# Similarity products of a windowed attention stage as three f16 products with split operands

## The chip, the core and the metric

The kernel runs on one NeuronCore of a Trainium2 chip. The metric is device time in microseconds (us) of one execution; lower is better. The engines are PE (TensorE; PEld is its weight loads), DVE (VectorE), ACT (ScalarE), POOL (GpSimd) and SP (SyncE, which issues the transfers).

## What is computed

An input of 2 x 2048 tokens of 256 numbers goes through a layer norm, then through two branches whose outputs are added to it. The attention branch, cut to what matters:

```python
h = rmsnorm(x, gamma)
q, k, v = jnp.split(h @ w_qkv, 3, axis=-1)      # 16 heads of 64
q, k, v = fold(q), fold(k), fold(v)             # windows of 128 tokens
k = concatenate([pm_k, k]); v = concatenate([pm_v, v])   # 16 learned rows ahead: 144 keys
sim = einsum('bwhid,bwhjd->bwhij', q, k) * DIM_HEAD ** (-0.5)
attn = softmax(where(mask, sim, -inf))          # causal inside the window
out = einsum('bwhij,bwhjd->bwhid', attn, v) @ w_out
```

The other branch picks, for each token and each of 8 heads, 8 of 4096 experts by two top-8 searches over products with 64 keys and a top-8 over their sums, and adds their outputs.

## The kernel before, in words

The program has two blocks. The first one (lines 107 to 1280) does attention and the expert selection in 16 iterations (NI) of 256 tokens, which are two windows (W); the second one does the experts' products, and nothing in it is changed. All engines have their own instruction list, written out by hand in the order in which it runs; they are coupled by semaphores. The diff changes line numbers; those here are of the kernel before.

One iteration of the first block on PE (`body`, lines 1108 to 1259): eight products `qk0` to `qk7` (queries, then keys, each 256 wide and twelve matmuls in f16: high and low parts of operands as three products, `split3`), in the middle of them a projection of the iteration before (`wo1`), then values `v0`, `v1`, then eight groups n = 0 to 7 of four heads each (NG). Group n has its similarity products `qk(n)` (lines 1170 to 1186), the transposes of the probabilities (`transpose_probs`), and the product with the values (`pv`). `qk(n + 1)` is issued ahead of the transposes of group n; between groups stand `v2`, `v3`, the score products `sc0` to `sc3` for the experts, transposes of tables and of outputs, and the projection `wo0`. PSUM has two banks `aux` for all the outputs that are used once (list USES), two pairs of banks `sim`, one `ptb` and one `pvb`.

ACT (lines 584 to 724) empties the banks of `qk0` to `qk7` into `qT` and `kT` in f32 (line 608), for each group n does four exponentials (line 666: from `sim`, with `negmax` as bias), and copies the transposed probabilities from `ptb` to `probT` (line 702). DVE (lines 726 to 985) takes the row maxima of `sim` (`maxima`, line 888), normalises the outputs (line 906), and does the expert selection of the token blocks before (`choose`, lines 338 to 441), cut into pieces that are put between. In particular, after the addition of `wo1` (line 848) it works off the last pieces of one selection (lines 385 to 441) and the first three of the next (lines 338 and 345) ahead of `maxima(0)`. POOL (lines 550 to 582) does one small packing operation per two groups (`probpm`, line 577) and the seven small steps of the roots (`rr`, lines 555 to 567).

The similarity products of one group, before, in f32; each f32 matmul is two on PE. `rows` is one half of the 128 rows of the array, since a head has 64:

```python
for j in range(2):
    for par in range(2):
        c = 2 * (n % 4) + j
        rows = slice(par * DH, (par + 1) * DH)
        last = pe.matmul(sim[n % 2][:, par, j * KJ:(j + 1) * KJ],
                         qT[rows, c, w * P:(w + 1) * P], kT[rows, c, w, :], start=False, stop=(j == 1))
```

## Time and profile before

| | |
|---|---|
| median of three runs | 1728.94 us (1728.7 to 1729.83) |
| the profiled execution's own time | 1733.52 us |
| its span, first to last instruction | 1731.8 us |
| PE busy | 1670.6 us (96%) |
| DVE busy | 1468.5 us (85%) |
| ACT busy | 860.1 us (50%) |
| POOL busy | 95.1 us (5%) |
| mean granted TensorE clock | 0.987 of full speed |

The span is shorter than the time by 1.7 us, which lie around it. The first block takes about half of the span (to some 885 us); an iteration of it repeats nearly to the last 0.01 us, so that one iteration can be read for fifteen. All rows below from one iteration are of the one that begins at 409.4 us.

### The profile page before, as it was taken

The numbers are of one execution on the slowest core, as the hardware profiler recorded it, in microseconds if no ns is written. First come the engines' busy times: TensorE is split into PE (matmuls) and PEld (weight loads), VectorE is DVE, ScalarE is ACT, GpSimd is POOL, SyncE is SP. The second block draws the span as 40 slices with busy tenths as digits, with TensorE's granted clock in tenths as the row PEclk, the third lists the DMA queues.
The fourth block names the chain that finished last, engine by engine and source line by source line (L and its number), as shares of the span: only waits on it lengthen the run. The fifth ranks groups of instructions, "written<-read, shape, count | busy, mean of one in ns | idle before, by whom it ended". The sixth has DMA issues, their size and how long they took to land. (4 is left out here: it accounts for less than half of the span.)

```text
span 1731.8 us, 45388 instructions
## 1 busy us (share of the span) xinstructions
PE 1670.6 (96%) x16962; PEld 1410.6 (81%) x16962; DVE 1468.5 (85%) x4652; ACT 860.1 (50%) x2134; POOL 95.1 (5%) x224
## 2 busy tenths in 40 slices
PE   5999999999999999999986999999999999999999
PEld 5677777777877777777775889998988899998888
DVE  5488888888888888888867898999999999989996
ACT  2655566555566555666545444444444444444442
POOL 1000000000000000000004000000000000000000
PEclk9999999999999999999988999999999999999999
DMA  8011110111100111101300000000000000000000
GB/s 296 6 41 41 39 32 20 33 41 39 41 25 21 39 41 39 32 20 35 136 28 10 7 25 24 23 17 11 18 23 23 23 23 20 20 6 23 24 29 14
DMA packets 44984, 60.65 MB, mean 35 GB/s; under 512 B 5504, under 2 KB 38272, under 8 KB 44416
## 3 DMA queue, kind: packets, MB, share of 16 engines
q1 hardware_dynamic: 44928, 59.92, 10.7%
q8 instruction: 33, 0.54, 0.1%
q14 instruction: 23, 0.19, 0.0%
HBM read 43.98 MB, written 15.93 MB: 35 GB/s over the span
## 5 line engine op out<-in xcount | busy, mean ns | idle before, releaser
L1448 ACT ACTIVATE tok_h<-early 128x512 f16<-128x512 f32 x256 | 161.3, 630 | 281.8 <-DVE early L1542 281.3
L328 PE MATMUL ups<-upw_h,tok_l 128*128 128x256 f16 x1024 | 280.3, 274 | 1.6 <-DVE tok_l L1550 1.6
L330 PE MATMUL ups<-upw_h,tok_h 128*128 128x256 f16 x1024 | 280.2, 274 | 0.0
L329 PE MATMUL ups<-upw_l,tok_h 128*128 128x256 f16 x1024 | 280.2, 274 | 0.0
L330 PE MATMUL dps<-zb,wd_h 128*128 128x256 f16 x1024 | 279.1, 273 | 0.0
L329 PE MATMUL dps<-zb,wd_h 128*128 128x256 f16 x1024 | 279.1, 273 | 0.0
L328 PE MATMUL dps<-zb,wd_l 128*128 128x256 f16 x1024 | 279.1, 273 | 0.0
L1438 ACT ACTIVATE early<-dps,undo_d 128x512 f32<-128x512 f32 x256 | 175.9, 687 | 179.9 <-PE dps L330 179.0
L1542 DVE SCALAR_TENSOR_TENSOR early<-cps,g_s,early 128x512 f32<-128x512 f32 x256 | 189.3, 745 | 52.3 <-ACT early L1438 32.4
L666 ACT ACTIVATE prob<-sim,negmax 128x144 f32<-128x144 f32 x512 | 188.1, 392 | 25.9 <-DVE negmax L888 25.9
L1550 DVE TENSOR_TENSOR tok_l<-early,tok_h 128x512 f16<-128x512 f32 x256 | 174.6, 682 | 3.7
L328 PE MATMUL aux<-zhl,wqkv_l 128*128 128x256 f16 x512 | 140.3, 274 | 5.6 <-DVE wqkv_l L789 4.8
L330 PE MATMUL aux<-zhl,wqkv_h 128*128 128x256 f16 x512 | 140.1, 274 | 0.0
L329 PE MATMUL aux<-zhl,wqkv_h 128*128 128x256 f16 x512 | 140.1, 274 | 0.0
L1215 PE MATMUL pvb<-v,probT 128*128 128x64 f32 x1024 | 128.5, 269 | 0.0
L1215 PEld LDWEIGHTS pvb<-v,probT 128*128 128x128 f32 x1024 | 125.0, 193 | 0.0
L888 DVE TENSOR_REDUCE negmax<-sim 128x4 f32<-128x576 f32 x128 | 95.2, 754 | 25.1 <-PE sim L1184 24.5
L666 ACT ACTIVATION_READ_ACCUMULATOR prob<-sim,negmax 128x1 f32 x512 | 112.5, 220 | 0.0
L330 PEld LDWEIGHTS ups<-upw_h,tok_h 128*128 128x128 f16 x1024 | 100.6, 98 | 12.1
L329 PEld LDWEIGHTS dps<-zb,wd_h 128*128 128x128 f16 x1024 | 100.2, 98 | 11.6
L330 PEld LDWEIGHTS dps<-zb,wd_h 128*128 128x128 f16 x1024 | 100.2, 98 | 11.6
L328 PEld LDWEIGHTS ups<-upw_h,tok_l 128*128 128x128 f16 x1024 | 100.6, 98 | 11.0 <-DVE tok_l L1550 1.8
(221 smaller groups left out, 3725.2 us busy)
## 6 DMA issues: line engine op xcount, KB each, us to landing
xin<-in_L_attn_x SPq DMA_DIRECT2D x17, 256.0 KB, 3.9
rows<-in_L_ffn_expert_up SPq DMA_DIRECT2D x1, 4096.0 KB, 13.6
z_scratch<-zhl SPq DMA_DIRECT2D x16, 256.0 KB, 2.0
share<-in_L_ffn_expert_up SPq DMA_DIRECT2D x8, 512.0 KB, 3.9
xres<-in_L_attn_x SPq DMA_DIRECT2D x16, 256.0 KB, 2.8
out<-y SPq DMA_DIRECT2D x32, 128.0 KB, 1.7
share<-in_L_ffn_expert_down SPq DMA_DIRECT2D x8, 512.0 KB, 3.8
early<-in_L_ffn_expert_down SPq DMA_DIRECT2D x1, 4096.0 KB, 12.0
```

The costliest lines, as they stand in the source:

```text
L328: pe.matmul(outp, wl, xh, start=first, stop=False)
L329: pe.matmul(outp, wh, xl, start=False, stop=False)
L330: return pe.matmul(outp, wh, xh, start=False, stop=last)
L666: last = act.activation(prob[n // 2 % 2][:, slot, :], sim[n % 2][:, par, j * KJ:(j + 1) * KJ], ACT.Exp, bias=negmax[:, n, par, j:j + 1], s ...
L888: dve.tensor_reduce(out=negmax[:, n], in_=sim[n % 2][:, :, 0:2 * KJ].rearrange("p e (j k) -> p e j k", k=KJ), axis=AX.X, op=ALU.max, negat ...
L1215: pe.matmul(pvb[:, slot * DH:(slot + 1) * DH], probT[n % 2][:, hh], v[:, n // 4, head * DH:(head + 1) * DH], start=(slot == 0), stop=False)
L1438: act.activation(g[:, :, 2 * m:2 * m + 2].rearrange("p w c t -> p c w t"), dps[m % 2][:].rearrange("p c (w t) -> p c w t", w=W), ACT.Gelu, ...
L1448: act.activation(tok_piece(tok_h, n), tok_piece(g, n), ACT.Copy).then_inc(tok_hi, 1)
L1542: dve.scalar_tensor_tensor(out=gv, in0=cps[n % 3][:].rearrange("p e q c -> p c (e q)"), scalar=g_s[:], in1=gv, op0=ALU.mult, op1=ALU.mult) ...
L1550: dve.tensor_tensor(out=tok_piece(tok_l, n), in0=tok_piece(g, n), in1=tok_piece(tok_h, n), op=ALU.subtract).then_inc(tok_lo, 1)
```

## The change

Queries and keys are kept as pairs of f16 arrays, a high part and a low part (`qT_h`, `qT_l`, `kT_h`, `kT_l`), and the similarity product of a head is the sum of three f16 products, low by high, high by low and high by high. Powers of two taken from the data (`qk_s`, `pmk_s`) bring them into the range of f16, and the exponential undoes them by its scale (`sim_s`).

```diff
             def qk_views(m):
+                st = stage[m % 3]
+                if m < 4:
+                    return (qT_h[:, 2 * m:2 * m + 2, :], qT_l[:, 2 * m:2 * m + 2, :],
+                            st.rearrange("p (c t) -> p c t", c=2))
+                c = slice(2 * m - 8, 2 * m - 6)
+                return kT_h[:, c, :, PM:KJ], kT_l[:, c, :, PM:KJ], st.rearrange("p (c w t) -> p c w t", c=2, w=W)
...
+            stage = [b[:].rearrange("p c t -> p (c t)") for b in probT] + [sb("stage2", [P, BANK], F32)[:]]
...
+                def qk_low(i, m):
+                    pool.wait_ge(qk_hi, 8 * i + m + 1)
+                    hi, lo, st = qk_views(m)
+                    pool.tensor_tensor(out=lo, in0=st, in1=hi, op=ALU.subtract).then_inc(qk_lo, 1)
+
                 def body(i):
+                    for m in range(8):
+                        qk_low(i, m)
                     for half in range(4):
...
+                    def qk_high(m):
+                        hi, lo, st = qk_views(m)
+                        wait_emptied(act, i, f"qk{m}")
+                        act.activation(hi, st, ACT.Copy).then_inc(qk_hi, 1)
+
+                    def empty_qk(m):
+                        if m >= 3:
+                            act.wait_ge(qk_lo, 8 * i + m - 2)
+                        elif m == 0 and not first:
+                            act.wait_ge(qk_lo, 8 * i)
+                        empty(i, f"qk{m}", stage[m % 3], bank(f"qk{m}")[:], scale=qk_s[:, m // 4:m // 4 + 1])
+                        if m > 0:
+                            qk_high(m - 1)
...
                     for m in range(4):
-                        empty(i, f"qk{m}", qT[:, 2 * m:2 * m + 2, :],
-                              bank(f"qk{m}")[:].rearrange("p (c t) -> p c t", c=2), scale=undo_q[:])
+                        empty_qk(m)
...
                     empty_v(0)
+                    qk_high(7)
                     empty_v(1)
...
-                                    bias=negmax[:, n, par, j:j + 1], scale=1.0,
+                                    bias=negmax[:, n, par, j:j + 1], scale=sim_s[:],
...
                         act.wait_ge(pt_done, NG * i + n + 1)
+                        if n == 0:
+                            act.wait_ge(qk_lo, 8 * i + 8)
                         act.activation(probT[n % 2][:], ptb[:], ACT.Copy).then_inc(pt_ev, 1)
...
                     def maxima(n):
                         dve.wait_ge(qk_done, NG * i + n + 1)
-                        dve.tensor_reduce(out=negmax[:, n], in_=sim[n % 2][:, :, 0:2 * KJ].rearrange(
-                            "p e (j k) -> p e j k", k=KJ), axis=AX.X, op=ALU.max, negate=True).then_inc(max_done, 1)
+                        dve.tensor_reduce(out=rawmax[:, n], in_=sim[n % 2][:, :, 0:2 * KJ].rearrange(
+                            "p e (j k) -> p e j k", k=KJ), axis=AX.X, op=ALU.max, negate=True).then_inc(max_raw, 1)
+                        dve.wait_ge(max_raw, NG * i + n + 1)
+                        dve.tensor_scalar(out=negmax[:, n], in0=rawmax[:, n], scalar1=sim_s[:], scalar2=None,
+                                          op0=ALU.mult).then_inc(max_done, 1)
...
-                        if n == 0:
-                            wait_emptied(pe, i, "qk7")
+                        if n < 4:
+                            pe.wait_ge(qk_lo, 8 * i + 5 + n)
...
                         for j in range(2):
-                            for par in range(2):
-                                c = 2 * (n % 4) + j
-                                rows = slice(par * DH, (par + 1) * DH)
-                                last = pe.matmul(sim[n % 2][:, par, j * KJ:(j + 1) * KJ],
-                                                 qT[rows, c, w * P:(w + 1) * P], kT[rows, c, w, :],
-                                                 start=False, stop=(j == 1))
+                            c = 2 * (n % 4) + j
+                            for qs, ks in ((qT_l, kT_h), (qT_h, kT_l), (qT_h, kT_h)):
+                                for par in range(2):
+                                    rows = slice(par * DH, (par + 1) * DH)
+                                    last = pe.matmul(sim[n % 2][:, par, j * KJ:(j + 1) * KJ],
+                                                     qs[rows, c, w * P:(w + 1) * P], ks[rows, c, w, :], start=False,
+                                                     stop=(j == 1 and qs is qT_h and ks is kT_h))
```

Left out of the diff: in the setup DVE finds the scales (a third column beside the two maxima that it already found, and `qk_scales`, six operations on one or two columns and four on 128 x 128, put between the weights' low parts), and writes the learned keys once to `pmkT` in place of eight copies into `kT`.

On ACT, in an iteration of the loop, around the emptying of `qk1` to `qk4`, before (`qT`, `kT` from `aux`; `oT_h` belongs to the projection):

```order
L608 ACTIVATE qT<-aux,undo_q 128x512 [waits aux_full]
L616 ACTIVATE oT_h<-ptb 128x512 [waits late_full]
L607 REGISTER_ALU
L608 ACTIVATE qT<-aux,undo_q 128x512 [waits aux_full]
L607 REGISTER_ALU
L608 ACTIVATE qT<-aux,undo_q 128x512 [waits aux_full]
L607 REGISTER_ALU
L608 ACTIVATE kT<-aux,undo 128x4x128 [waits aux_full]
```

and with the change:

```order
L640 ACTIVATE probT<-aux,qk_s 128x512 [waits aux_full]
L328 ISA
L657 ACTIVATE qT_h<-probT 128x512 [waits aux_act]
L648 ACTIVATE oT_h<-ptb 128x512 [waits late_full]
L639 REGISTER_ALU
L640 ACTIVATE stage<-aux,qk_s 128x512 [waits aux_full]
L328 REGISTER_ALU
L657 ACTIVATE qT_h<-probT 128x512 [waits aux_act]
L661 REGISTER_ALU
L639 REGISTER_ALU [waits qk_lo]
L640 ACTIVATE probT<-aux,qk_s 128x512 [waits aux_full]
```

Each bank is emptied into one of three stages (two of them are `probT`), and the high part of unit m - 1 is written behind the emptying of unit m; from the fourth unit on the emptying also waits for POOL (`qk_lo`).

On POOL, at the head of an iteration, where before only the packing (L577, now L609) stood:

```order
L597 TENSOR_TENSOR kT_l<-probT,kT_h 128x4x128 [waits qk_hi]
L595 REGISTER_ALU
L597 TENSOR_TENSOR kT_l<-stage,kT_h 128x4x128 [waits qk_hi]
L595 REGISTER_ALU
L597 TENSOR_TENSOR kT_l<-probT,kT_h 128x4x128 [waits qk_hi]
L595 REGISTER_ALU
L597 TENSOR_TENSOR kT_l<-probT,kT_h 128x4x128 [waits qk_hi]
L609 TENSOR_TENSOR probpm<-prob,one 128x128 [waits exp_done] x2
```

Eight of them per iteration, four for queries and four for keys, each with two inputs in SBUF.

On DVE, from the last pieces of a selection to the first two maxima, with the change (before, the rows were the same without L967):

```order
L429 TENSOR_TENSOR pick<-rank,iota 128x512
L438 TENSOR_TENSOR cand<-pick,topf 128x512 [waits t_pick,t_topf]
L438 TENSOR_TENSOR cand<-pick,topf 128x512
L448 TENSOR_TENSOR cand<-cand 128x2x256 [waits t_prod]
...
L362 MAX top<-sc 128x8 x16
L369 TENSOR_TENSOR cand<-top 128x512 [waits t_top]
L963 ISA
L964 TENSOR_REDUCE rawmax<-sim 128x4 [waits qk_done]
L967 TENSOR_SCALAR negmax<-rawmax,sim_s 128x4 [waits max_raw]
L963 REGISTER_ALU
L964 TENSOR_REDUCE rawmax<-sim 128x4 [waits qk_done]
L967 TENSOR_SCALAR negmax<-rawmax,sim_s 128x4 [waits max_raw]
```

The new operation stands behind every maximum and waits for it; the exponentials wait for the new operation.

## Rows read from the trace of the kernel before

**Rows 1.** Stretches of one iteration: busy us of each engine, with counts; granted clock.
```profile
409.43:462.20 52.77, 52.13 (x412) 40.88 (x411) 44.58 (x227) 30.18 (x98) 4.24 (x11) 1.00 0.10 34
```
**Rows 2.** Timeline of PE, one group: start, us, what, count.
```profile
439.00 0.76 PE L1184 MATMUL sim<-kT,qT 64*128 64x144 f32 x8
439.69 0.39 PE L328 MATMUL aux<-wsc_h,zhl 128*128 128x512 f16 x1
```
**Rows 3.** A stretch inside that group, products of `qT` alone: PE, PEld, ACT.
```profile
439.22:439.24 0.02, 0.02 (x4) 0.02 (x4) 0.00 (x0) 1.00 0.00 0
```
**Rows 4.** Timeline of PE, second block: sixteen f16 products of 64 columns.
```profile
1302.77 0.63 PE L1638 MATMUL cps<-units 128*128 128x64 f16 x16
1303.23 0.27 PE L328 MATMUL ups<-upw_h,tok_l 128*128 128x256 f16 x1
```
**Rows 5.** Timeline of ACT in the iteration.
```profile
423.83 0.69 ACT L608 ACTIVATE kT<-aux,undo 128x512 f32<-128x512 f32 x1 [0.62 <-PE aux L330]
429.98 0.21 ACT L666 ACTIVATION_READ_ACCUMULATOR prob<-sim,negmax 128x1 f32 x1
430.07 0.69 ACT L608 ACTIVATE v<-aux,undo 128x512 f32<-128x512 f32 x1
432.07 0.64 ACT L702 ACTIVATE probT<-ptb 128x512 f32<-128x512 f32 x1
```
**Rows 6.** One tile's instructions: ns, least, median, most (`tok_h`, then `probT`).
```profile
L1448 ACT ACTIVATE tok_h<-early x256: 628/630/632, 931.2 to 1716.7; 128x512 f16<-128x512 f32 x128
L702 ACT ACTIVATE probT<-ptb x128: 588/591/645, 60.4 to 879.0; 128x512 f32<-128x512 f32 x128
```
**Rows 7.** The same for tiles `upw_l`, `rr` and `right`.
```profile
L1409 POOL TENSOR_TENSOR upw_l<-rows,upw_h x16: 1147/1156/2249, 907.8 to 930.9; 128x512 f16<-128x512 f32 x16
L561 POOL TENSOR_TENSOR rr<-rr,mv x17: 194/424/429, 6.3 to 864.6; 128x2 f32<-128x2 f32 x17
L1525 DVE TENSOR_TENSOR right<-onehot,wpart x64: 1210/1215/1523, 920.8 to 1708.7; 128x2048 f16<-128x2048 f16 x64
```
**Rows 8.** Timelines of DVE and POOL where they meet.
```profile
910.31 2.28 DVE L1508 TENSOR_TENSOR left<-ids,iota 128x4096 bf16<-128x4096 bf16 x1
911.36 2.25 POOL L1409 TENSOR_TENSOR upw_l<-rows,upw_h 128x512 f16<-128x512 f32 x1 [1.10 <-ACT upw_h L1442]
921.84 1.18 POOL L1409 TENSOR_TENSOR upw_l<-rows,upw_h 128x512 f16<-128x512 f32 x1 [1.10 <-ACT upw_h L1442]
922.58 1.52 DVE L1525 TENSOR_TENSOR right<-onehot,wpart 128x2048 f16<-128x2048 f16 x1
442.54 0.42 DVE L414 TENSOR_TENSOR cand<-pick,topf 128x512 bf16<-128x512 bf16 x1
442.60 0.42 POOL L561 TENSOR_TENSOR rr<-rr,mv 128x2 f32<-128x2 f32 x1
```
**Rows 9.** Timeline of DVE in the iteration.
```profile
418.67 0.42 DVE L848 TENSOR_TENSOR y<-aux,xres 128x256 f32<-128x256 f32 x1 [0.34 <-PE aux L330]
421.48 0.76 DVE L405 TENSOR_TENSOR pick<-rank,iota 128x512 bf16<-128x512 bf16 x2
424.68 0.28 DVE L441 SCALAR_TENSOR_TENSOR tab<-high,keyi 128x128 f32<-128x128 f32 x1
427.77 1.41 DVE L888 TENSOR_REDUCE negmax<-sim 128x4 f32<-128x576 f32 x2
435.52 0.15 DVE L373 TENSOR_SCALAR big<-big 128x1 f32<-128x1 f32 x1
```
**Rows 10.** Timeline of PE, transposes of the first two groups.
```profile
430.90 0.60 PE L1196 MATMUL ptb<-ident,prob 128*128 128x128 f32 x4
432.85 0.63 PE L1196 MATMUL ptb<-ident,prob 128*128 128x128 f32 x4
```
**Rows 11.** Iteration 0: PE's idle time, and the stretch behind it with its clock.
```profile
58.55 1.11 PE L1196 MATMUL ptb<-ident,prob 128*128 128x128 f32 x4 [3.43 <-ACT prob L666]
58.11:64.90 6.79, 6.35 (x31) 5.43 (x32) 1.47 (x3) 5.25 (x22) 0.40 (x1) 0.50 0.05 16
```

More of the change, by code:

```diff
@@ L630, in body @@
                     for m in range(4):
[L631 to L632 removed]
+                        empty_qk(4 + m)
                         if first and m == 0:
@@ L729, in rows_set @@
                         for par in range(2):
-                            for w in range(W):
-                                last = dve.tensor_copy(kT[par * DH:(par + 1) * DH, 4 * half:4 * half + 4, w, 0:PM],
-                                                       rows[par * DH:(par + 1) * DH, :, par, :])
+                            last = dve.tensor_copy(pmkT[par * DH:(par + 1) * DH, 4 * half:4 * half + 4, :],
+                                                   rows[par * DH:(par + 1) * DH, :, par, :])
                     last.then_inc(set_ev, 1)
@@ L785, in scales, with qk_scales @@
                                       op0=ALU.mult, op1=ALU.mult).then_inc(w_scale, 1)
+                def qk_scales():
+                    dve.wait_ge(qk_scale, 1)
+                    dve.tensor_scalar(out=qk_pow[:, 0, 1:2], in0=wpow[:, 1, 2:3], scalar1=2.0 ** -8,
+                                      scalar2=qk_pow[:, 0, 0:1], op0=ALU.mult, op1=ALU.max).then_inc(qk_scale, 1)
+                    dve.wait_ge(qk_scale, 2)
+                    dve.reciprocal(qk_pow[:, 1], qk_pow[:, 0]).then_inc(qk_scale, 1)
+                    dve.tensor_scalar(out=sim_s[:], in0=qk_pow[:, 0, 0:1], scalar1=qk_pow[:, 0, 1:2],
+                                      scalar2=ROOT * 2.0 ** -(2 * QK_BITS), op0=ALU.mult, op1=ALU.mult).then_inc(qk_scale, 1)
+                    dve.wait_ge(qk_scale, 4)
+                    dve.tensor_scalar(out=pmk_s[:], in0=qk_pow[:, 1, 1:2], scalar1=2.0 ** QK_BITS, scalar2=None,
+                                      op0=ALU.mult).then_inc(qk_scale, 1)
+                    dve.tensor_scalar(out=qk_s[:], in0=qk_pow[:, 1], scalar1=wpow[:, 1, 0:1],
+                                      scalar2=2.0 ** (QK_BITS - W_BITS - Z_BITS), op0=ALU.mult,
+                                      op1=ALU.mult).then_inc(qk_scale, 1)
+                    dve.wait_ge(qk_scale, 6)
+                    for w in range(W):
+                        dve.tensor_scalar(out=kT_h[:, :, w, 0:PM], in0=pmkT[:], scalar1=pmk_s[:], scalar2=None,
+                                          op0=ALU.mult).then_inc(pmk_hi, 1)
+                    dve.wait_ge(pmk_hi, W)
+                    for w in range(W):
+                        dve.scalar_tensor_tensor(out=kT_l[:, :, w, 0:PM], in0=pmkT[:], scalar=pmk_s[:],
+                                                 in1=kT_h[:, :, w, 0:PM], op0=ALU.mult,
+                                                 op1=ALU.subtract).then_inc(pmk_lo, 1)
                 def wqkv_low(t, k):
@@ L1174, in qk @@
                             pe.wait_ge(exp_done, NG * i + n - 1)
-                        if n == 0:
-                            wait_emptied(pe, i, "qk7")
+                        if n < 4:
+                            pe.wait_ge(qk_lo, 8 * i + 5 + n)
+                        if n == 0 and first:
+                            pe.wait_ge(pmk_lo, W)
                         for par in range(2):
```

57 lines of the change are left out of this document (38 added, 19 removed).

## The prediction, made before the changed kernel had run

> **What bounds the kernel now.** I read the share of busy time first, then one iteration by stretches, then that iteration's timeline engine by engine. In an iteration of 52.77 us PE is busy 52.13 us [rows 1], so PE sets the pace and anything that shortens its list would count, as long as nobody makes it wait. DVE is busy 44.58 us of the same stretch, but what matters is where its 8 us of idle time lie: from the addition of `wo1` at 418.67 to the maxima at 427.77 [rows 9] it works without a gap. The exponentials of group 0 wait for the first of these maxima, the transposes on PE for the exponentials. The last exponential of group 0 ends at 429.98 + 0.21 = 430.19, and PE comes for it at 430.90 [rows 5, 10]: 0.7 us to spare. For group 1 the copy into `probT` starts at 432.07 and ends at 432.71, PE goes on at 432.85 [rows 5, 10]: 0.14 us to spare. So PE is the bound with DVE and ACT right behind it at one place, and that place is where the change puts new work.
>
> **What the change saves on PE.** A group's eight f32 passes of 144 columns take 439.69 - 439.00 = 0.69 us [rows 2]; 0.23 us after the first start four are in flight [rows 3], so the two halves of the array run side by side and there are four steps of 0.17 us. Twelve f16 products are six steps. Sixteen f16 products of 64 columns take 1303.23 - 1302.77 = 0.46 us [rows 4], 0.029 us each with their weight loads hidden, so 144 columns are 0.065 us and six steps 0.39 us. Four f32 steps at twice the column time are 0.52 us, which leaves 0.17 us of entry and exit in the 0.69. New group: 0.39 + 0.17 = 0.56 us, a saving of 0.13; I take 0.15, since the exit of a shorter product is shorter. The bounds are a loss of 0.34 (six steps at the f32 step of 0.17) and a gain of 0.3. If nothing else changed, 128 groups x 0.15 = 19 us would be won.
>
> **What it adds.** *ACT, high parts:* eight copies from SBUF to f16 per iteration, 0.63 us each [rows 6], between emptyings of 0.69 us with 0.62 us of idle time ahead of each [rows 5], so 1.31 us apart. Operations of ACT overlap by about 0.1 us (the last exponential's read ends at 430.19, the next one starts at 430.07 [rows 5]), so the pair takes 0.6 + 0.53 us and fits into 1.31: hidden. One copy delays `oT_h` and with it DVE by 0.5 us, of which 0.34 us were idle time of DVE [rows 9]: 0.2 us late at 418.67.
>
> *ACT, exponentials:* `scale` becomes a pointer. Emptying 512 columns with a pointer takes 0.69 us [rows 5], copying 512 without one 0.59 us [rows 6]: 0.09 us each, 0.36 us a group. Bounds 0 and 0.36.
>
> *DVE, negmax:* an operation on 4 columns that waits for the maximum ahead of it. A small one takes 0.15 us [rows 9] and starts about 0.03 us after what it waits for; since operations otherwise overlap by 0.09, I take 0.25 us a group.
>
> *POOL, low parts:* eight subtractions of 128 x 512 per iteration, the same shape and types as `upw_l`: 1.16 us, once 2.25 [rows 7]. POOL has time for them. The high part behind an emptying is ready 0.6 + 0.63 us after that began; the emptying at 423.83 [rows 5] is the fourth of four keys' units 1.31 us apart, and `v0`'s follows, so five of the eight low parts can start at about 421.1, 422.4, 423.7, 425.1 and 426.4. The first three fall at 414 to 418, where DVE reads mostly one operand: nothing counted.
>
> **Where POOL and DVE meet.** This is the heart of it. DVE's `left` (two inputs in SBUF) ran from 910.31 to 912.59; a subtraction of POOL that was issued at 911.36 took 2.25 us in place of 1.16, as if it had started when `left` ended. The other way round, DVE's `right` at 922.58, while POOL was at work until 923.02, took 1.52 us in place of 1.215 [rows 7, 8]. And in the attention stage the tiny `rr` step takes 424 ns in place of 194 when it meets the lookup `cand<-pick,topf`, and ends between the first and the second of that pair [rows 7, 8]: who asks first gets its turn, an operation of POOL is let in between two of DVE. The five late low parts now fall exactly on DVE's chain of nine operations with two inputs in SBUF, from `pick` (421.48) to `tab` (424.96) [rows 9], each of which waits for the one ahead or its pair. Walk through it: the first low part (421.2 to 422.35) holds `pick` back by 0.6 us; the second comes in behind the first `pick`, the third behind the second, the fourth and fifth behind the two `cand`, each holding DVE for about 1.0 us. With the 0.2 us of ACT that is 4.7 us. `tab` ends at 429.6 in place of 424.96. Bounds: 0 (if they do not exclude each other for such short operations) and 5 x 1.16 = 5.8.
>
> The Trainium skill (SBUF — State Buffer, "SBUF: two separate sides") has the shared ports held for the whole instruction; the trace frees `right` at 922.58 + 0.31 = 922.89, 0.13 us before POOL's end. By the page the sum below would be 5 x 0.13 x 15 = 10 us higher.
>
> **The sum for an iteration.** (1) The first maximum with its new operation is ready 4.7 + 0.25 = 4.95 us later. (2) The exponentials of group 0 end at 430.19 + 4.95 + 0.36 = 435.5; PE resumes there in place of 430.90, after some 5.0 us of idle time. (3) On ACT the exponentials of group 1 follow, so `probT` is copied by 432.71 + 4.95 + 0.72 = 438.4 and PE's next transposes start there in place of 432.85: 5.55 us late. (4) The clock. In iteration 0 PE was idle for 3.43 us before these same transposes, and was granted half its clock for 6.79 us from about the moment it resumed [rows 11]. An idle time of 5 us should do the same in every iteration. PE loses half of what it works in that stretch, some 2.9 us with part of it lying in the idle time; 0.9 us of that lie in wait (3) anyway: 2.0 us, bounds 0 and 3.4. (5) DVE is then 5 us and eight new operations late, but PE is later still, so the maxima of groups 3 to 7 are in time; five shorter groups give back 5 x 0.15 = 0.75. Sum: 5.55 + 2.0 - 0.75 = 6.8 us.
>
> Fifteen iterations: 102 us. Iteration 0 has the same gate, reached through ACT's `wout_h`; the eight copies make it later by 8 x 0.53 less ACT's idle time there: 3.5 us (0 to 6). In the setup the scales lie beside PE's and ACT's other work there: 0, at most 2. The second block is untouched: 0. Against the profiled execution's own time 1733.5 + 105.5 = 1839; the runs shown have a median 4.6 us lower, so 1728.9 + 105.5 = **1834 us**.
>
> **The rivals.**
> *The collisions count, the clock stays.* The idle time in an iteration may be cut in two or the clock may hold: 1834 - 15 x 2.0 = 1804. Against it is the 3.43 us case. 0.15.
> *Few collisions.* If DVE's short operations mostly keep their turn and POOL waits, DVE is held twice rather than five times: 3 x 1.0 x 15 = 45 us less and no long idle time, 30 less: 1760 to 1775. The `rr` rows speak against it. 0.12.
> *No collision.* Then the first group is ready 0.2 + 0.25 + 0.36 us later, which eats the 0.7 us to spare; `probT` is 0.2 + 0.25 + 0.72 late against 0.14: 1.0 us, given back by 0.75: +0.3 an iteration, with iteration 0 about 1737, and about 1729 if the pointer costs half. 0.07, shared between no change and slower.
> *Faster.* PE's saving lands whole, since DVE is let through and the pointer is free (one read of both pointers): 128 x 0.15 = 19 us, up to 0.19 a group: 1705 to 1715. It decides if DVE reaches its maxima less than 0.3 us late. For it: PE is 99% busy in the stage. Against it: 0.25 us of new work of DVE alone. 0.08.
> *Loads set the pace of f16.* If 64-row f16 products do not hide their loads or do not run side by side, a group takes six steps of 0.17 us = 1.03: 0.5 us worse in five groups, 15 x 5 x 0.49 = 37 us on top: 1871. Rows 4 show loads hidden at 0.029 us, but for 128 rows. 0.05.
>
> The Trainium skill (TensorE: Matmul & The Clock Gate, "LDWEIGHTS (loading the stationary operand)") gives a load by its columns alone, 128 / 1.2 = 107 ns whatever the rows. As an estimate from that page a step would be 0.107 instead of 0.065, and the sum 6 x 0.042 x 5 x 15 = 19 us higher; the 0.029 us of rows 4 speak against it.
>
> **How the numbers follow.** My forecast has 0.53, the rivals 0.47 as given. About 0.2% is what a measurement of this kernel can tell from no change (3.5 us). Faster: 0.09; within: 0.03; slower: 0.88. The range leaves out the two cases without collisions and the far end of the f16 one: from 1765 (few collisions) to 1865 (all collisions and the clock's full 3.4 us, 21 us more, and a quarter of the 37 us of slow f16 steps).
>
> **What would show it.** In the profile after: POOL subtractions (L597) of more than 1.2 us, `pick` and `cand` of 1.4 us in place of 0.42; PE idle before the transposes of group 0 for about 5 us, 15 times, released by ACT; stretches of half clock in every iteration; a group's products at 0.5 to 0.56 us; exponentials at 0.48 in place of 0.39. I am wrong if `pick` and `cand` keep 0.42 us beside POOL, or if PE's idle time there is under 1 us.

## The result, and the profile after

The changed kernel takes **1847.2 us** (median of 4 runs, 1845.1 to 1849.7) beside 1728.8 us of the kernel before on the same chip: the ratio is 1.068, 95% interval 1.0666 to 1.0693. It is slower, by 118 us, 13 us more than predicted, and inside the range. The profiled execution has a span of 1847.7 us. Of the runs below, one execution of e3 (5857 us) and one of e7 (5452 us) fell into a slower state, and the times given for these two are the medians of their other three.

Engines (busy us, share of the span, instructions), the queue of instruction transfers (count, MB, share) and two groups of instructions, from the page of the kernel after:

```profile
span 1847.7 us, 46991 instructions
PE 1679.9 (91%) x17474; PEld 1406.2 (76%) x17474; DVE 1569.6 (85%) x4786; ACT 972.4 (53%) x2262; POOL 250.5 (14%) x352
q14 instruction: 55, 0.44, 0.1%
L714 ACT ACTIVATE prob<-sim,negmax,sim_s 128x144 f32<-128x144 f32 x512 | 234.6, 480 | 104.1 <-DVE negmax L967 104.1
L1280 PE MATMUL ptb<-ident,prob 128*128 128x128 f32 x512 | 91.8, 309 | 90.3 <-ACT prob L714 90.3
```

The queue and the exponentials of the kernel before:

```profile
q14 instruction: 23, 0.19, 0.0%
L666 ACT ACTIVATE prob<-sim,negmax 128x144 f32<-128x144 f32 x512 | 188.1, 392 | 25.9 <-DVE negmax L888 25.9
```

PE now idles 90.3 us ahead of the transposes of the probabilities, and ACT 104.1 us ahead of the exponentials where it idled 25.9: both wait down the same line, for DVE's `negmax`. The row of q14 is easily passed over: 55 transfers of instructions, where the kernel before has 23. It turns out to be the step that the prediction lacks.

What PE does at that gate, from its timeline (start, us, what, count, idle time ahead and who ended it):

```profile
410.38 0.24 PE L1268 MATMUL sim<-kT_h,qT_l 64*128 64x144 f16 x2
410.45 0.23 PE L1268 MATMUL sim<-kT_l,qT_h 64*128 64x144 f16 x2
...
410.86 0.42 PE L1261 MATMUL sim<-maskneg,identb 128*128 128x288 bf16 x2
...
419.68 1.11 PE L1280 MATMUL ptb<-ident,prob 128*128 128x128 f32 x4 [5.22 <-ACT prob L714]
```

The saving is there and larger than forecast: pairs of f16 products follow each other by some 0.065 us ((410.70 - 410.38) / 5, the sixth pair starting at 410.70), and the six steps of a group last 410.86 - 410.38 = 0.48 us where eight f32 passes took 0.69 [rows 2]. From 414.46 on PE idles for 5.22 us.

Why, from DVE's timeline and POOL's of the same time:

```profile
405.07 1.13 DVE L418 TENSOR_SCALAR ranki<-besti 128x64 uint32<-128x64 uint32 x1
406.13 0.18 DVE L420 TENSOR_SCALAR ranki<-besti 128x64 uint32<-128x64 uint32 x1
406.34 1.21 DVE L423 CAST rank<-ranki 128x128 bf16<-128x128 uint32 x1
407.59 1.73 DVE L429 TENSOR_TENSOR pick<-rank,iota 128x512 bf16<-128x512 bf16 x2
409.42 2.49 DVE L438 TENSOR_TENSOR cand<-pick,topf 128x512 bf16<-128x512 bf16 x2
411.94 0.42 DVE L448 TENSOR_TENSOR cand<-cand 128x512 bf16<-128x512 bf16 x1
```

```profile
405.00 1.16 POOL L597 TENSOR_TENSOR qT_l<-probT,qT_h 128x512 f16<-128x512 f32 x1 [2.98 <-ACT qT_h L657]
406.31 1.16 POOL L597 TENSOR_TENSOR kT_l<-probT,kT_h 128x512 f16<-128x512 f32 x1 [0.15 <-ACT kT_h L657]
407.62 1.41 POOL L597 TENSOR_TENSOR kT_l<-stage,kT_h 128x512 f16<-128x512 f32 x1 [0.15 <-ACT kT_h L657]
408.99 2.63 POOL L597 TENSOR_TENSOR kT_l<-probT,kT_h 128x512 f16<-128x512 f32 x2
```

The starts alternate: 405.00 POOL, 405.07 DVE (held to 406.2), 406.31 POOL, 406.34 DVE (held to 407.55), 407.59 DVE, 407.62 POOL. As soon as POOL has ended (411.62), DVE's operations have their old durations. `pick` took 0.76 us for its two [rows 9], now 1.73.

PE's idle time of 5.0 to 5.2 us stands in each of the seven iterations of the first loop, which last 59.5 us on average where they took 52.8 (from one `y` of DVE to the same one an iteration later). One of the longer ones:

```profile
393.50:453.40 59.90, 53.44 (x445) 41.54 (x444) 51.21 (x236) 37.18 (x106) 14.05 (x19) 0.94 0.10 30
```

In the second loop the first iteration takes 58.4 us and the six behind it 62.3 on average. At the start of each of those six DVE stands still without waiting for another engine:

```profile
570.76 0.42 DVE L924 TENSOR_TENSOR y<-aux,xres 128x256 f32<-128x256 f32 x1 [0.74 <-PE aux L354]
573.87 0.69 DVE L369 TENSOR_TENSOR cand<-top 128x512 f32<-128x512 f32 x1 [2.68 <-issue]
...
577.96 0.09 DVE L376 MATCH_VALUE_LOAD topi<-top,sc 128x8 f32 x1 [2.22 <-issue]
```

"issue" says that the profile shows nothing that DVE waited for. The view of the DMA queues has something for that time: in one iteration of the second loop (633 to 695 us), besides the data queue,

```profile
q14 instruction: 5, 0.04, 0.2%
```

five transfers of instructions, 0.04 MB in all, so about 8 KB each. A stretch of the first loop (454 to 512 us) has none, nor has an iteration of the second loop before the change (568 to 620.8 us).

### The profile page after: what moved, and what is told of

Same layout as the page of the kernel before. It is cut to its first block and busy times, and to the rows that moved or that the text cites. A ratio compares the mean times of both kernels' runs of the same rounds, so it can differ in the third digit from the quotient of the medians.

```text
span 1847.7 us, 46991 instructions
## 1 busy us (share of the span) xinstructions
PE 1679.9 (91%) x17474; PEld 1406.2 (76%) x17474; DVE 1569.6 (85%) x4786; ACT 972.4 (53%) x2262; POOL 250.5 (14%) x352
## 5 line engine op out<-in xcount | busy, mean ns | idle before, releaser
L714 ACT ACTIVATE prob<-sim,negmax,sim_s 128x144 f32<-128x144 f32 x512 | 234.6, 480 | 104.1 <-DVE negmax L967 104.1
L1280 PE MATMUL ptb<-ident,prob 128*128 128x128 f32 x512 | 91.8, 309 | 90.3 <-ACT prob L714 90.3
L1280 PEld LDWEIGHTS ptb<-ident,prob 128*128 128x128 f32 x512 | 69.2, 159 | 116.1 <-ACT prob L714 101.9
L1299 PE MATMUL pvb<-v,probT 128*128 128x64 f32 x1024 | 133.4, 276 | 0.0
L1299 PEld LDWEIGHTS pvb<-v,probT 128*128 128x128 f32 x1024 | 130.8, 200 | 0.0
L964 DVE TENSOR_REDUCE rawmax<-sim 128x4 f32<-128x576 f32 x128 | 96.5, 754 | 21.2 <-PE sim L1268 19.4
L714 ACT ACTIVATION_READ_ACCUMULATOR prob<-sim,negmax,sim_s 128x1 f32 x512 | 110.2, 215 | 0.0
L640 ACT ACTIVATE probT<-aux,qk_s 128x512 f32<-128x512 f32 x96 | 66.0, 688 | 81.8 <-PE aux L354 76.8
```

The lines of the kernel that those rows point to most:

```text
L714: last = act.activation(prob[n // 2 % 2][:, slot, :], sim[n % 2][:, par, j * KJ:(j + 1) * KJ], ACT.Exp, bias=negmax[:, n, par, j:j + 1], s ...
L964: dve.tensor_reduce(out=rawmax[:, n], in_=sim[n % 2][:, :, 0:2 * KJ].rearrange("p e (j k) -> p e j k", k=KJ), axis=AX.X, op=ALU.max, negat ...
L1280: last = pe.transpose(ptb[:, hh], prob[n // 2 % 2][:, 4 * (n % 2) + hh, PM:KJ], ident[:])
L1299: pe.matmul(pvb[:, slot * DH:(slot + 1) * DH], probT[n % 2][:, hh], v[:, n // 4, head * DH:(head + 1) * DH], start=(slot == 0), stop=False)
```

## The experiments

The theory after the result had four parts: POOL's subtractions hold DVE (most of the loss), the clock falls behind PE's idle time, the pointer scale and the `negmax` operation lengthen the gate, and the place of DVE's loop in the instruction stream costs about 3 us in each iteration of the second loop. The rivals: ACT's staged copies and high parts make group 0 late by themselves, and the second loop is slow for its data traffic. "First loop" below is the usual length of its iterations: 52.8 us before, 59.5 after.

On the chips of these runs the kernel before took 1730.2 to 1731.4 us instead of 1728.8, so a difference to 1847.2 can be off by 2 us or so. e1, e5, e10 and e11 leave out the low parts, and e5, e6, e7, e10 and e11 the undoing of the scales, so their similarities are other numbers. The zeroing of the low arrays in e1, e5, e10 and e11 delays the first iteration: PE takes up its first products of the loop's kind (`aux<-zhl,wqkv_l`) at 38.1 to 38.2 us there and at 35.0 to 35.2 in the kernels before and after.

**e1, POOL's work without its length.** From the changed kernel:

```diff
-pool.tensor_tensor(out=lo, in0=st, in1=hi, op=ALU.subtract).then_inc(qk_lo, 1)
+pool.tensor_tensor(out=tiny[:, m:m + 1], in0=one[:], in1=one[:], op=ALU.subtract).then_inc(qk_lo, 1)
```

with `qT_l` and the streamed part of `kT_l` set to zero in the setup.

> The changed kernel, but GpSimd's eight subtractions of 128x512 in each iteration become subtractions of one column that touch none of the staged arrays; waits and semaphores stay as they are. The low parts of the queries and of the streamed keys are left at zero, so part of the similarity is left out. Theory A (GpSimd's subtractions hold VectorE's instructions, and VectorE's lateness idles TensorE): the cast of the ranks takes 0.23 us again instead of 1.21, the pick and cand instructions 0.42 us instead of up to 1.4, the chain to tab ends some 4 us earlier, TensorE's idle time ahead of group 0's transposes falls from 5.1 us to 0.5-1.3 us, the granted clock stays high there, and the time is 1847 - 15 x 6.0 = 1757 us, 1745 to 1775. Rival B (ScalarE's staging and high parts make group 0 late by themselves): the idle time stays above 3 us and the time above 1815 us. Rival C (the low parts on which the products wait come late): group 0's products start earlier, but VectorE's instructions still take over 1.2 us, and the time stays above 1830 us.

Measured: 1770.4 us, first loop 53.8. Theory A. DVE's timeline of e1:

```profile
431.54 0.20 DVE L420 TENSOR_SCALAR ranki<-besti 128x64 uint32<-128x64 uint32 x1
431.65 0.19 DVE L422 TENSOR_SCALAR ranki<-besti 128x64 uint32<-128x64 uint32 x1
431.88 0.23 DVE L425 CAST rank<-ranki 128x128 bf16<-128x128 uint32 x1
432.14 0.76 DVE L431 TENSOR_TENSOR pick<-rank,iota 128x512 bf16<-128x512 bf16 x2
433.00 0.76 DVE L440 TENSOR_TENSOR cand<-pick,topf 128x512 bf16<-128x512 bf16 x2
```

From `ranki` to the end of `cand` it is 433.76 - 431.54 = 2.22 us, in the changed kernel 411.91 - 405.07 = 6.84: the holds are 4.6 us. What is left in e1 is an idle time of PE of 0.55 us at group 0, and a new one at group 1 (PE's timeline):

```profile
441.56 0.66 PE L1286 MATMUL ptb<-ident,prob 128*128 128x128 f32 x4 [0.55 <-ACT prob L720]
...
444.53 0.63 PE L1286 MATMUL ptb<-ident,prob 128*128 128x128 f32 x4 [1.11 <-ACT probT L758]
```

**e2, POOL's work alone.** To the kernel before, eight subtractions of the same shape, whose result nobody reads, on arrays that DVE does not touch at that time, timed by the query and key banks:

```diff
+def extra(i, m):
+    wait_emptied(pool, i, f"qk{m}")
...
+    pool.tensor_tensor(out=idle16[:], in0=wout[:, 0:2].rearrange("p c d -> p (c d)"),
+                       in1=wsc_h[:, 0, 0:BANK], op=ALU.subtract).then_inc(idle_done, 1)
```

> The kernel before, with eight subtractions of 128x512 on GpSimd added to each iteration, started by the emptying of the query and key banks, on arrays that nothing else uses at that time and with a result that nobody reads. Nothing else of the change is in it. Theory A (the collisions alone are the price): VectorE's ranki, rank cast, pick and cand instructions are held for up to 1.2-1.4 us each as in the changed kernel, the maxima of group 0 are late by about 4.4 us, TensorE waits about 4.4 us ahead of group 0's transposes and loses 1.5-2 us to the clock: 1729 + 15 x 6.1 = 1820 us, 1800 to 1835. Rival B (it is ScalarE's work, or the wait on the low parts, that makes group 0 late): VectorE's instructions may lengthen, but the time stays within 1728-1745 us. Rival D (the subtractions hold VectorE only where both use the same arrays): the cast stays at 0.23 us and the time at 1729 us.

Measured: 1806.8 us (ratio 1.043, 1.0407 to 1.0449). A again: an idle engine's useless work costs 76 us. DVE in e2:

```profile
221.32 1.07 DVE L396 TENSOR_SCALAR ranki<-besti 128x64 uint32<-128x64 uint32 x1
222.52 1.21 DVE L401 CAST rank<-ranki 128x128 bf16<-128x128 uint32 x1
```

The cast takes 1.21 us as in the changed kernel, though the two engines share no array, which excludes D. PE's idle time ahead of group 0 is 2.79 us, less than the 4.4 expected: there are four holds of 0.8 to 1.0 us, 3.6 us in all, no pointer scale and no `negmax` operation. Iterations last 57.2 and 59.0 us in turn; in the shorter ones the clock is low for some 3.4 us, in the longer ones for 6.8. The stretches of one iteration of 59.0 us (length, busy us of PE, PEld, DVE, ACT, POOL with counts; granted clock):

```profile
234.30:235.80 1.50, 1.50 (x15) 1.11 (x15) 1.50 (x17) 1.50 (x8) 0.00 (x0) 0.99 0.00 0
235.80:242.60 6.80, 6.61 (x31) 4.73 (x30) 4.75 (x25) 3.73 (x15) 0.40 (x1) 0.50 0.05 14
242.60:250.00 7.40, 7.40 (x58) 5.38 (x56) 6.07 (x31) 4.74 (x18) 2.52 (x7) 1.00 0.00 0
```

PE's idle time ended at 234.3. The clock fell to 1.2 GHz at 235.8, when PE had been at work again for 1.5 us, and stayed there for 6.8 us, nearly all of it under load.

**e3, the place of the loop.** From the changed kernel:

```diff
 up_scale()
+for n in range(40):
+    dve.memset(padded[:, n:n + 1], 0.0)
 with dve.Fori(NI // 2, NI - 1) as i:
```

> The changed kernel with 40 memsets of one column ahead of VectorE's second loop, each about 0.06 us, once. Theory L (the second loop's body of VectorE, eight instructions longer than before, comes to lie over one more 8192-byte piece of instructions than are kept, so pieces are fetched again in each iteration; the trace of the changed kernel has five such transfers in each of the six iterations of that loop and none in the first loop): moved by 40 instructions the body lies over one piece fewer, the transfers go, VectorE's 2.68 us of idle time at the loop's start goes, and the time is 1847 + 2 - 15 = 1834 us, 1829 to 1838. Rival M (the second loop is slower for its DMA traffic or its own work, whatever the place of its instructions): 1848 us with the transfers still there.

Measured: 1826.7 us. Forty useless instructions make the kernel 20.5 us faster. The second loop's iterations, but for its first, take 59.0 us on average like those of the first loop (59.1), the page has 24 instruction transfers instead of 55, and the DMA view of one of these iterations (629 to 687 us) shows the data queue alone. M is out; the time is 7 us below L's 1834, and 2 us below its range.

**e4, a filler for the clock.** In the changed kernel, 20 f16 matmuls of 512 columns ahead of the wait for group 0's exponentials:

```diff
+for _ in range(20):
+    pe.matmul(ptb[:].rearrange("p c t -> p (c t)"), qT_h[:, 2, 0:P],
+              qT_h[:, 0:2, :].rearrange("p c t -> p (c t)"), start=True, stop=True)
+pe.wait_ge(exp_done, NG * i + n + 1)
```

> The changed kernel, with 20 f16 matmuls of 512 columns, whose result nobody uses, put in the place where TensorE idles ahead of group 0's transposes in iterations 1 to 15 (4.3 us at the full clock beside 5.1 us of idle time). Theory K (part of the loss is the clock that falls after the idle time): with the filler the granted clock stays at 1.0 there, the stretch behind it runs some 2 us faster, and the time is 1847 - 15 x 2.0 = 1817 us, 1805 to 1830. Rival N (the clock costs nothing, since another engine sets the pace behind the idle time): 1845 to 1850 us, with the clock high. Rival O (the filler runs at half clock and takes 8.6 us, so it delays the transposes): over 1850 us.

Measured: 1835.2 us, between the ranges of K and N: K's direction at about half its size. The clock is worth 12 us. One iteration of e4:

```profile
386.30:444.80 58.50, 55.14 (x465) 41.34 (x464) 51.07 (x236) 37.18 (x106) 14.05 (x19) 1.00 0.10 30
```

The clock is full throughout, and the iteration takes 58.5 us beside 59.5. In the changed kernel part of the slow stretch often lies where PE does nothing anyway, since the fall precedes PE's return. So in these three stretches of the kernel after, where PE is back at 242.03:

```profile
235.00:241.50 6.50, 1.80 (x9) 0.60 (x7) 6.25 (x35) 1.44 (x7) 0.00 (x0) 0.99 0.00 0
241.50:243.50 2.00, 1.47 (x6) 0.99 (x6) 2.00 (x22) 2.00 (x9) 0.00 (x0) 0.50 0.00 0
243.50:248.50 5.00, 5.00 (x37) 4.14 (x38) 4.00 (x23) 4.25 (x16) 0.40 (x1) 0.52 0.06 20
```

**e5, the products alone.** From the changed kernel: no POOL subtractions, no staging, `empty(i, f"qk{m}", qk_views(m)[0], inp, scale=qk_s[...])` straight into the f16 arrays, `scale=1.0`, and

```diff
-dve.tensor_reduce(out=rawmax[:, n], ...).then_inc(max_raw, 1)
...
+dve.tensor_reduce(out=negmax[:, n], ...).then_inc(max_done, 1)
```

> Only the similarity products of the change: three f16 products of 64 rows each. ScalarE empties the query and key banks straight into the f16 arrays, there are no staged copies, no low parts (the low arrays hold zeros throughout), no GpSimd subtractions, no wait on them, the maxima go straight to the exponentials, and the exponentials take the constant scale 1.0. The low parts and the undoing of the power-of-two scales are left out. Theory A (TensorE sets the pace, and a group's products fall from 0.69 to 0.48 us): 8 x 0.15 to 8 x 0.21 us less in each of 16 iterations, 1729 - 16 x 1.45 = 1706 us, 1700 to 1711. Rival P (VectorE's chain, not TensorE, sets the pace as soon as the products shrink): 1720 to 1730 us with new idle time of TensorE ahead of group 0's transposes. Rival Q (the products' gain is eaten by weight loads of 64 rows that don't overlap): group's products 0.6 us or more and a time above 1715 us.

Measured: 1735.8 us (1.0034, 1.0022 to 1.0045), a little slower than before and outside all three theories (the time fits Q, the products of 0.48 us do not). But the first loop is 51.7 us an iteration, with PE's waits at the two gates 0.8 us in sum:

```profile
352.10:403.80 51.70, 50.54 (x445) 39.41 (x444) 44.37 (x228) 30.19 (x98) 4.41 (x11) 1.00 0.11 34
```

The second has 54.4 to 55.8 us, and the page 54 instruction transfers. DVE's loop body has its old length again; only what stands ahead of the loops is longer, by six instructions in the trace's count. So the place in the stream is enough for the trouble, with the body's old length.

**e10**, e5 with e3's edit:

```diff
+for n in range(40):
+    dve.memset(padded[:, n:n + 1], 0.0)
```

> The products-only kernel (three f16 products of 64 rows, ScalarE writing f16 directly, low parts zero and the scales not undone) with 40 memsets of one column ahead of VectorE's second loop. Its first-loop iterations took 51.7 us beside 52.8 before, those of its second loop 54.5 with instruction transfers. Theory L (place of the loop's instructions): all iterations at 51.7 us, no transfers, 1735.8 - 6 x 3 + 2 = 1719 us or, from the kernel before, 1729 - 15 x 1.05 = 1713 us: 1711 to 1721 us, faster than before. Rival M: 1735 to 1738 us.

Measured: 1717.5 us (0.992, 0.9905 to 0.9935), every iteration of the second loop but its first (52.7) at 51.7. The change's three products are worth 14 us (1731.4 to 1717.5 on one chip) if nothing else of the change comes with them, although this run also carries the zeroing and the 40 instructions.

**e8, the kernel before at another place:**

```diff
+for n in range(28):
+    dve.memset(padded[:, n:n + 1], 0.0)
 with dve.Fori(NI // 2, NI - 1) as i:
```

> The kernel before with 28 memsets of one column ahead of VectorE's second loop, and nothing of the change. 
Measured: 1755.3 us (1.0147, 1.0129 to 1.0165), L, 1 us above its range. The page of e8 has 53 instruction transfers. An iteration of each of its loops (the second is the longest of six, the others take 56.6 to 56.8 us):

```profile
303.20:356.00 52.80, 52.16 (x413) 40.91 (x411) 44.64 (x228) 30.19 (x98) 4.24 (x11) 1.00 0.11 34
571.30:629.20 57.90, 54.11 (x412) 42.31 (x411) 44.64 (x228) 31.34 (x99) 4.24 (x11) 0.97 0.10 31
```

**e6, the exponentials' scale as a constant**, with `scalar1=one[:]` in the operation on the maxima:

```diff
-bias=negmax[:, n, par, j:j + 1], scale=sim_s[:],
+bias=negmax[:, n, par, j:j + 1], scale=1.0,
```

> The changed kernel with the exponentials' scale as the constant 1.0 in place of a pointer to one number per partition; the negated maxima are multiplied by a column of ones by the same instruction as before, so that VectorE's work stays. The undoing of the scales is left out. Theory A (the pointer costs each exponential 0.09 us, four of them lie between group 0's maxima and its transposes, and four more ahead of probT's emptying, for which TensorE now waits 1.1 us): exponentials of 0.39 us instead of 0.48, the 1.1 us wait falls to some 0.4 us, and the time is 1847 - 16 x 0.7 = 1836 us, 1831 to 1842. Rival R (ScalarE has slack everywhere but at group 0): 1841 to 1847 us.

Measured: 1832.2 us, A. The exponentials take 392 ns instead of 480, the idle time at group 0 falls from 5.2 to 4.9 us, and the first loop takes 57.9. The pointer costs some 15 us. The wait of 1.1 us for `probT` is not there in e6, but it is hardly there in the changed kernel either: the slow clock fills it. It stands open where the clock is full, in e1 and e4.

**e7, the maxima passed on directly** (the same edit of DVE as in e5), with

```diff
-bias=negmax[:, n, par, j:j + 1], scale=sim_s[:],
+bias=negmax[:, n, par, j:j + 1], scale=one[:],
```

> The changed kernel without VectorE's multiplication of the negated maxima by the scale (eight small instructions in each iteration); the exponentials take a column of ones as their scale pointer, so ScalarE's work stays. The undoing of the scales is left out. Theory L (both the 0.25 us in the chain and the eight instructions count: without them VectorE's second loop lies over three pieces of instructions again, no transfers of them in that loop, as the run with 40 more instructions ahead of it showed, worth 19.5 us): 1847 - 4 - 19.5 = 1823 us, 1818 to 1828. Rival M (the place of the instructions in that run helped by something else): only the 0.25 us each, 1843 us, with five instruction transfers in each iteration of the second loop.

Measured: 1842.6 us, far from L's 1823 and within 1 us of M's 1843, by another route. In the first loop the operation was worth more than the 0.25 us that both counted (58.1 us an iteration, 1.4 less), but the body's second copy had its fetches all the same, as M says (53 transfers on the page): idle time of PE of 2.4 to 2.7 us at its start, 61.7 to 65.7 us an iteration. M's reason, that the instructions put ahead in e3 helped by something else than their place, does not follow: e5, e8 and e10 bear the place out. What fails is L's assumption that eight instructions fewer in the body bring the transfers to an end.

**e11, ACT's extra copies alone**: e1 with e6's `scale=1.0`, e5's direct maxima and e3's memsets:

```diff
-dve.tensor_scalar(out=negmax[:, n], in0=rawmax[:, n], scalar1=sim_s[:], ...
-... scale=sim_s[:],
+... scale=1.0,
+for n in range(40): dve.memset(padded[:, n:n + 1], 0.0)
```

What stays beside the products is the staging and the high parts.

> The changed kernel with one-column operations in place of GpSimd's subtractions (low parts zero), the constant scale 1.0 in the exponentials, the maxima passed on without their multiplication, and 40 memsets ahead of VectorE's second loop. Left of the change: the products, and ScalarE's staged copies and eight high parts. Theory A (what was left in the run without collisions, 53.8 us for an iteration, is the scale's pointer, 4 + 4 exponentials x 0.09, and VectorE's 0.25 us): 53.8 - 0.7 - 0.3 = 52.8 us or less, all of ScalarE's extra copies hidden: between 51.7 and 52.9 us, 1713 to 1732 us. Rival B (the high parts and staged copies themselves delay group 0): 53.3 us or more for an iteration, over 1735 us, with idle time of TensorE of about 1 us ahead of group 0's or 1's transposes.

Measured: 1725.5 us, 52.0 an iteration: A. Eight more copies of ACT, with the waits that come with them, cost 0.3 us an iteration against e10. That is 4 of the 8 us between the two; the rest lies ahead of the loops (DVE's first `y` comes at 99.35 us instead of 93.98), and was not followed. Rival B, ACT as the cause of the loss, is out.

**e12, POOL's subtractions in four pieces** of 128 columns, from the changed kernel:

```diff
+for q in range(4):
...
+    last = pool.tensor_tensor(out=a[1], in0=a[2], in1=a[0], op=ALU.subtract)
+last.then_inc(qk_lo, 1)
```

> The changed kernel with each of GpSimd's eight subtractions of 512 columns cut into four of 128 columns, the last of which signals. Theory A (a VectorE instruction that meets a GpSimd one is held until that one ends, so the price of a collision is the length of GpSimd's instruction): holds of at most some 0.35 us in place of 1.0, VectorE late by about 2.1 us in place of 4.6, TensorE's idle time ahead of group 0's transposes about 2.8 us in place of 5.2, and 1847 - 15 x 2.5 = 1810 us, 1795 to 1822. Rival S (an instruction waits for the whole run of pieces, or is held by each again): idle time of 4.5 us or more, 1840 us and above. Rival T (GpSimd's pieces cost so much more in sum that the low parts come late for the products): idle time ahead of the products themselves, over 1830 us.

Measured: 1819.8 us, A. DVE and POOL in e12:

```profile
392.36 0.38 DVE L423 CAST rank<-ranki 128x128 bf16<-128x128 uint32 x1
392.78 1.12 DVE L429 TENSOR_TENSOR pick<-rank,iota 128x512 bf16<-128x512 bf16 x2
394.00 1.03 DVE L438 TENSOR_TENSOR cand<-pick,topf 128x512 bf16<-128x512 bf16 x2
```

```profile
391.43 1.62 POOL L603 TENSOR_TENSOR qT_l<-probT,qT_h 128x128 f16<-128x128 f32 x4 [2.31 <-ACT qT_h L664]
393.01 2.31 POOL L603 TENSOR_TENSOR kT_l<-probT,kT_h 128x128 f16<-128x128 f32 x4
```

A piece takes 0.40 us alone (1.62 / 4) and the cast is held for 0.15 us instead of 0.98. PE's idle time at group 0 is 2.0 us (2.8 expected), the first loop 56.2 to 56.6. The same low parts are computed, and an iteration is 3 us shorter because POOL lets go more often. In the second loop most iterations are 61.4 us; why the fetches weigh 5 us there was not followed.

**e9, one f16 product, in the kernel before:**

```diff
-qT = sb("qT", [P, CH, BLK], F32)
-kT = sb("kT", [P, CH, W, KJ], F32)
+qT = sb("qT", [P, CH, BLK], F16)
+kT = sb("kT", [P, CH, W, KJ], F16)
```

> The kernel before with the query and key arrays declared f16: one f16 product for each head and pair in place of one f32 product, four matmuls in a group in place of eight recorded ones, and nothing else changed. The similarity is computed from queries and keys rounded to f16. Theory A (TensorE sets the pace, and the stretch of a group's products falls from 0.69 us to about 0.2): the products-only run turned 8 x 0.21 = 1.7 us of saved products into 1.05 us for each iteration of 52.8; 8 x 0.5 = 4 us at that rate give 2.5 us, at the full rate 4 us: 1729 - 16 x 3.0 = 1681 us, 1662 to 1692. Rival P (VectorE or ScalarE sets the pace after the first microsecond): 1705 to 1715 us with idle time of TensorE ahead of group 0's transposes.

Measured: **1698.9 us** (0.9813, 0.98 to 0.9827), faster than both kernels, between the ranges of A and P. One iteration, and PE's longest wait in it (who waited for whom: us in total, times, longest):

```profile
345.00:395.70 50.70, 48.86 (x381) 37.39 (x380) 44.28 (x228) 30.18 (x98) 4.40 (x11) 1.00 0.11 35
```

```profile
PE ptb L1196 <- ACT probT L702: 1.0, 1, 1.0
```

PE's list is 3.3 us shorter than before (52.13 us [rows 1]) and the iteration 2.1 us: 1.0 us went into group 1's gate, where ACT had had 0.14 us to spare. It is a two-line edit of less precision: queries and keys are rounded to f16 once, where the change keeps a low part as well.

## Why the prediction was right or wrong, step by step

The runs form a ladder for an iteration of the first loop, each rung one difference or two: 52.8 before; 51.7 with the products alone (e10); 52.0 with ACT's staging and high parts (e11); 53.8 with pointer scale and `negmax` operation (e1); 58.5 with POOL's subtractions and the clock held up (e4); 59.5 with the clock (after). The pointer scale, the maxima and the collisions were each also taken out or put in by themselves (e6, e7, e2).

*PE's saving.* Forecast 0.15 us a group, measured 0.21 (0.69 to 0.48). Eight groups would be 1.7 us. PE's list does get 1.6 us shorter (52.13 to 50.54 us busy in e5), the iteration 1.1, since PE's waits grow by 0.5. That is still more than the 0.75 that I had put down for the last five groups. The "slow loads" rival is out: a pair follows the last by 0.065 us, the number worked out from rows 4. As an estimate from the Trainium skill (TensorE: Matmul & The Clock Gate, "LDWEIGHTS (loading the stationary operand)"), which has a load of 128 columns take 128 / 1.2 ns, a step would have been 0.107 us. The trace does not agree: these loads of 64 rows have a median of 94 ns, and the steps follow each other by less than one load.

*ACT.* High parts hidden but for 0.2 us: measured 0.3 (e11 against e10).

*Pointer scale and maxima.* 0.09 us each was right (480 against 392 ns), the operation took 0.23 (0.25 forecast). The size of the two together was not: 1.8 us from e11 to e1, where 0.25 + 0.72 = 0.97 had been counted. PE's waits in an iteration of e1, then of e11:

```profile
PE ptb L1286 <- ACT probT L758: 1.1, 1, 1.1
PE ptb L1286 <- ACT prob L720: 1.1, 2, 0.6
PE aux L1184 <- DVE pmT_l L980: 0.7, 1, 0.7
```

```profile
PE ptb L1286 <- ACT probT L759: 0.8, 1, 0.8
PE aux L1184 <- DVE pmT_l L978: 0.4, 1, 0.4
PE ptb L1286 <- ACT prob L721: 0.2, 1, 0.2
```

2.9 us against 1.4: besides groups 0 and 1 a second exponential gate and the wait for `pmT_l` at the end grew, places where I had counted on DVE and ACT being early. e6 and e7 took 1.6 and 1.4 us off an iteration of the changed kernel, each more than the price that the sum gave it; in their first loops the slow stretch is mostly 3.4 us long, where it is mostly 6.8 in the changed kernel, which is a part of it. The rest stays open.

*Collisions.* The heart of the prediction holds: e1 takes them away (-77 us with the clock that they cost), e2 makes them in the old kernel (+76). Forecast 4.7 us of delay with 0.2 of it ACT's; measured holds of 4.6, and 4.7 us an iteration from e1 to e4. The mechanism was drawn too narrowly: I had counted operations with two inputs in SBUF, but two of the holds, 0.93 us for `ranki` and 0.98 for the cast, hit operations with one input. That the total fits owes something to chance. Why these two are held while the searches (`MAX8`, `FIND_INDEX8`) keep their durations (fifteen `MAX8` take 1.98 us beside POOL's pieces in e12 as they do with POOL idle), these runs do not show. The Trainium skill (SBUF — State Buffer, "SBUF: two separate sides") has the ports held for a whole instruction. e12 bears this out in the main: cut POOL's instruction to a third of its length and the hold shrinks with it.

*PE's idle time* of some 5.0 us, fifteen times: 5.0 to 5.2 us in fourteen iterations and 4.8 in the last. (The sum's own terms give 435.5 - 430.90 = 4.6, and 4.9 with two shorter groups ahead.)

*Iteration 0 and the setup.* Forecast 3.5 us for the gate of iteration 0, measured 62.44 - 58.55 = 3.9 at its first transposes, of which 2.5 us are left where the first loop begins. The setup's own time: forecast 0, measured 0.2.

*Clock.* Forecast 2.0 us, in every iteration: it falls in every one, and costs 1.0 in the first loop and 0.8 on average (e4, 12 us in fifteen). This term was mis-sized. I had taken 6.8 us from about the moment that PE resumes. The stretch starts between 0.4 us behind that moment and 2.8 us ahead of it, lasts 6.8 us in nine iterations, 3.4 in five and 10.2 in one, and fills the whole 1.1 us that PE would have waited at group 1.

*Sum of an iteration.* 6.8 forecast, 6.7 measured in the first loop, with errors that cancel: scale and maxima too small by about 0.8, clock too large by 1.0, the rest within 0.5. That this sum fits to 0.1 us is luck.

*What was missed.* The same price for all fifteen iterations, and a setup that only costs its own time. The change puts eight more instructions into DVE's loop body and more ahead of it, and the body's second copy then fetches instructions again in six iterations: 20.5 us (e3). The whole is 7 x 6.7 us for the first loop, 6 x 9.5 for these six, 2 x 5.9 for the two others and 2.5 for iteration 0, 118 us. Without the fetches the forecast would have been 7 us too high (1826.7 against 1834); with them it is 13 too low. Neither the diff nor the old trace shows such a cost; the page has its footprint, the 23 transfers on the instruction queue, and one should have asked what sets them. e5 shows how near the edge the kernel before stood: six instructions more ahead of the loop, in the trace's count, are enough.

The chances (0.53 for the forecast, 0.88 for slower) went to the case that came.

## What to carry to other kernels

An idle engine is not a free one: before work goes to GpSimd, look at what VectorE does at those times, and if they must meet, give GpSimd short instructions. Hold a change's instruction count against the loops behind it: if iterations of one copy of a loop are slower than those of another with the same work, and the idle time is put down to "issue", look at the instruction queue's transfers and move the loop before you look for another cause. And an experiment that removes instructions moves the code as well, so it should be read from iterations that fetch nothing, or be paired with a padded one.

## What the runs showed of the hardware that was not expected

- Place of a loop in the instruction stream: 28 useless instructions ahead of a loop added 25.0 us to the kernel before (1730.2 to 1755.3 on one chip), 40 took 20.5 us from the changed one and 18.3 us from e5 (in both cases across two chips). In each slow case the queue of instruction transfers had 53 to 55 entries on the page, in each fast one 23 or 24. How much of a loop is kept, and where its pieces begin, these runs do not show.
- POOL and DVE: an integer operation and a cast with a single input were held for about 1 us each by a subtraction of POOL's (1.13 and 1.21 us against 0.20 and 0.23), and as long in e2 (1.07 and 1.21), with no array in common.
- The clock can fall after PE has returned: 0.3 to 1.8 us after, in e2's fifteen iterations. So a shorter idle time (2.79 us) was followed by slow stretches that lay wholly under load, while part of most of those behind 5.2 us was hidden. Even 2.0 us of idle time (e12) was followed by one in every second iteration of the first loop.
